# Attention start-up on eight cores: the last chunk's norm moved ahead of older steps, the first softmax bound taken over three query tiles, seven norms put one per attention pair

## What was changed

The first bound covers three tiles (chunks 0 to 2). Its VectorE and ScalarE steps run in rounds 6 and 7, and its matmul runs within chunk 7's projection. On VectorE the reductions `kred(5)`, `qred(4)` and the query copy of chunk 5 (half of it goes to ScalarE) leave the place ahead of `norm(7)`. `scores(0)` no longer waits for `negB`. The squares `ksq` 6, 7 and `qsq` 5, 6, 7 are made by GpSimd into tiles of their own. Two of those five were ScalarE's before. On TensorE `knope(6)` follows `scores(0)`, and the last seven norms (`k` 5 to 7, `q` 4 to 7) stand one per attention pair, at pairs 6 to 11 and 20.

```diff
+        ksqL = {6: at("ksqL6", ...), 7: at("ksqL7", ...)}
+        qsqL = {r: at(f"qsqL{r}", ...) for r in (5, 6, 7)}
...
-        FEW, EARLY = 5, 8
+        FEW, EARLY = 3, 8
-        BOUND_BANK = (1, 6)
-        NORM_BANK = {("q", r): 6 if r == 7 else 4 for r in range(NCH)}
+        BOUND_BANK = (7, 6)
+
+        LATE = {6: ("q", 4), 7: ("k", 5), 8: ("q", 5), 9: ("k", 6), 10: ("q", 6), 11: ("k", 7), 20: ("q", 7)}
+        NORM_BANK = {("q", r): 4 for r in range(4)}
+        NORM_BANK.update({("k", r): 7 for r in range(5)})
+        NORM_BANK.update({what: 6 if k_ == 20 else 7 - 2 * (k_ % 2) for k_, what in LATE.items()})
...
@@ GpSimd
+                p.wait_ge(pe1, c("pe1", "x", 31))
+                qsquare(5)
                 p.wait_ge(pe1, c("pe1", "T", NCH - 1))
                 p.memset(ap3(zt, 0, [[S, P], [P, 32]]), 1.0).then_inc(pool1, 1)
                 c.up("pool1", "z")
+                ksquare(6)
+                qsquare(6)
+                ksquare(7)
+                qsquare(7)
... the three steps that make wuvb
-                qsquare(6)
-                ksquare(7)
-                qsquare(7)
...
@@ TensorE
+                def late(k):
+                    what, r = LATE[k]
+                    if what == "k":
+                        knorm(r)
+                    else:
+                        qnorm(r)
...
@@ round r of 8
                     if r >= 1:
                         turn(r - 1)
+                    if r == 7:
+                        bound(0)
                     main(r, 3)
                     if r >= 2:
                         qturn(r - 2)
+                    if 2 <= r < 7:
                         knorm(r - 2)
-                    if r >= 3:
+                    if 3 <= r < 7:
                         qnorm(r - 3)
-                    if r >= 1:
+                    if 1 <= r < 7:
                         knope(r - 1)
...
@@ scores(0)
-                        e.wait_ge(dve1, c("dve1", "negB", 0))
+                        e.wait_ge(dve1, c("dve1", "z", 6))
+                        e.wait_ge(dve1, c("dve1", "cqT", 6))
...
+                scores(0)
+                knope(6)
                 uq(6)
-                bound(0)
-                scores(0)
                 turn(7)
                 values(0)
                 qturn(6)
                 scores(1)
-                knorm(6)
                 scores(2)
                 knope(7)
-                qnorm(5)
                 values(1)
+                scores(3)
                 uq(7)
-                scores(3)
                 values(2)
                 scores(4)
-                qturn(7)
                 values(3)
                 scores(5)
+                qturn(7)
                 values(4)
-                knorm(7)
                 scores(6)
                 values(5)
-                qnorm(6)
                 scores(7)
+                late(6)
                 values(6)
                 scores(8)
+                late(7)
...
-                    if k == 20:
-                        qnorm(7)
+                    if k in LATE:
+                        late(k)
...
@@ VectorE, after the rounds
-                    if r >= 2:
+                    if 2 <= r < 7:
                         qcopy(r - 2)
                         kred(r - 2)
-                    if r >= 3:
+                    if 3 <= r < 7:
                         qred(r - 3)
-                bound_of(0)
+                    if r == 6:
+                        bound_of(0)
+                bound_spread(0)
                 norm(7)
                 qrope(6)
                 turned(7)
                 qcopy(6)
-                kred(6)
-                qred(5)
...
                 unnormed(0)
                 qrope(7)
+                unnormed(1)
                 qcopy(7)
-                unnormed(1)
-                kred(7)
                 unnormed(2)
-                qred(6)
+                late(6)
+                late(7)
                 unnormed(3)
...
+                    if k > EARLY and k - 1 in LATE:
+                        late(k - 1)
...
@@ ScalarE, after the rounds
-                root(0)
...
-                rstd(7)
+                exps(0)
                 queries(6)
-                exps(0)
-                ksquare(6)
-                qsquare(5)
                 qcopy(6)
                 exps(1)
                 keys(7)
                 exps(2)
                 queries(7)
                 exps(3)
+                exps(4)
                 qcopy(7)
```

More of the change, by code:

```diff
@@ L207, in _write @@
         wuvf = at("wuvf", 8 * CKV, F32, R_W)
+        ksqL = {6: at("ksqL6", D, BF16, o_ + 4096 * 2), 7: at("ksqL7", D, BF16, o_ + 4096 * 4)}
+        qsqL = {r: at(f"qsqL{r}", D, BF16, o_ + 4096 * (2 * r - 9)) for r in (5, 6, 7)}
         Wp = [at(f"wp{h}", D, BF16, R_W + 4096 * h) for h in range(H)]
@@ L419, in ksquare @@
                     p.wait_ge(dve1, c("dve1", "kr", r))
-                    p.wait_ge(pe1, c("pe1", "kn2", r - 1))
                     k_ = Kf[:, r * D:(r + 1) * D]
-                    p.tensor_tensor(ksq[:], k_, k_, op=ALU.mult).then_inc(pool1, 1)
+                    p.tensor_tensor(ksqL[r][:], k_, k_, op=ALU.mult).then_inc(pool1, 1)
                     c.up("pool1", "ksq", r)
@@ L426, in qsquare @@
                     p.wait_ge(act1, c("act1", "qc", r))
-                    p.wait_ge(dve1, c("dve1", "qT", r))
-                    p.wait_ge(pe1, c("pe1", "qn", r - 1))
-                    p.tensor_tensor(qsq[:], Q4[r][:], Q4[r][:], op=ALU.mult).then_inc(pool1, 1)
+                    if r > 5:
+                        p.wait_ge(dve1, c("dve1", "qT", r))
+                    p.tensor_tensor(qsqL[r][:], Q4[r][:], Q4[r][:], op=ALU.mult).then_inc(pool1, 1)
                     c.up("pool1", "qsq", r)
+                p.wait_ge(pe1, c("pe1", "x", 31))
+                qsquare(5)
                 p.wait_ge(pe1, c("pe1", "T", NCH - 1))
@@ L528, in knope @@
                     e.wait_ge(dve1, c("dve1", "zT", r))
+                    if r and r != 6:
+                        e.wait_ge(dve1, c("dve1", "qT", r - 1))
                     if r:
-                        e.wait_ge(dve1, c("dve1", "qT", r - 1))
                         e.wait_ge(act1, c("act1", "qc", r - 1))
@@ L537, in uq @@
                     e.wait_ge(dve1, c("dve1", "kr", r))
-                    if r:
+                    if 0 < r < 6:
                         e.wait_ge(dve1, c("dve1", "kred", r - 1))
-                    if r >= 2:
+                    elif r == 6:
+                        e.wait_ge(dve1, c("dve1", "negB", 0))
+                    elif r == 7:
+                        e.wait_ge(dve1, c("dve1", "qrope", 6))
+                    if 2 <= r < 6:
                         e.wait_ge(dve1, c("dve1", "qred", r - 2))
@@ L558, in knorm @@
                 def knorm(r):
-                    e.wait_ge(dve1, c("dve1", "qrope", r))
-                    e.wait_ge(*((act1, c("act1", "ksq", r)) if r < 7 else (pool1, c("pool1", "ksq", r))))
+                    if r < 5:
+                        e.wait_ge(dve1, c("dve1", "qrope", r))
+                    elif r == 5:
+                        e.wait_ge(dve1, c("dve1", "qT", 7))
+                    else:
+                        e.wait_ge(dve1, c("dve1", "kred", r - 1))
+                    e.wait_ge(*((act1, c("act1", "ksq", r)) if r < 6 else (pool1, c("pool1", "ksq", r))))
                     for g in range(NKV):
-                        i = e.matmul(bank(7)[32 * g:32 * g + 32, :], onesb[:, 0:32], ksq[:, g * 512:(g + 1) * 512],
-                                     start=True, stop=True)
+                        i = e.matmul(bank(NORM_BANK["k", r])[32 * g:32 * g + 32, :], onesb[:, 0:32],
+                                     (ksq if r < 6 else ksqL[r])[:, g * 512:(g + 1) * 512], start=True, stop=True)
                     i.then_inc(pe1, 1)
@@ L567, in qnorm @@
                 def qnorm(r):
-                    e.wait_ge(*((act1, c("act1", "qsq", r)) if r < 6 else (pool1, c("pool1", "qsq", r))))
-                    if r < 6:
+                    if r < 4:
                         e.wait_ge(dve1, c("dve1", "kr", r + 2))
-                    elif r == 6:
-                        e.wait_ge(act1, c("act1", "uq", 7, 0))
+                    elif r == 4:
+                        e.wait_ge(dve1, c("dve1", "qrope", 7))
+                    elif r < 7:
+                        e.wait_ge(dve1, c("dve1", "qred", r - 1))
                     else:
                         e.wait_ge(dve2, c("dve2", "ot", 3))
+                    e.wait_ge(*((act1, c("act1", "qsq", r)) if r < 5 else (pool1, c("pool1", "qsq", r))))
                     for g in range(NKV):
-                        i = e.matmul(bank(NORM_BANK["q", r])[32 * g:32 * g + 32, :], onesb[:, 0:32], qsq[:, g * 512:(g + 1) * 512],
-                                     start=True, stop=True)
+                        i = e.matmul(bank(NORM_BANK["q", r])[32 * g:32 * g + 32, :], onesb[:, 0:32],
```

(43 more changed lines are left out.)

## The program it belongs to

```python
cq = _t5_layer_norm(x @ w_dq, gamma_q)               # x: (2, 4096, 2048)
q = cq @ w_uq                                        # 16 heads: 96 plain + 32 rotated
ckv_kr = x @ w_dkv                                   # 128 latent + 64 for the rotated key
ckv = _t5_layer_norm(ckv_kr[..., :CKV], gamma_kv)
k_rope = _rope(ckv_kr[..., CKV:][:, None, :, :])
kv = ckv @ w_ukv                                     # 4 key heads of 64 + values of 256
...
scores = jnp.einsum('bgrqd,bgkd->bgrqk', qg, k_states) / jnp.sqrt(dqk)
scores = jnp.where(causal, -jnp.inf, scores)
attn = jax.nn.softmax(scores, axis=-1)
out = jnp.einsum('bgrqk,bgkv->bgrqv', attn, v_states)
...
x = _layernorm(x + out.reshape(...) @ w_o)
x = _layernorm(x + ffn(x))                           # two ternary-weight matmuls, squared ReLU
```

## Baseline

| What | Value |
|---|---|
| median of 3 runs | 1058.21 us |
| fastest run | 1056.94 us |
| profiled execution: time, span | 1058.54 us, 1057.0 us |
| PE busy | 963.0 us (91%) |
| DVE busy | 678.1 us (64%) |
| ACT busy | 476.1 us (45%) |
| POOL busy | 264.8 us (25%) |
| spans of the 8 cores | 1051.4 to 1057.0 us |
| mean granted TensorE clock of the cores | 0.980 to 0.989 |

### Its profile

One profiled execution on the slowest core, in us unless ns is written; L12 is line 12 of the kernel. 1 busy time (PEld: TensorE's weight loads), 2 busy tenths in 40 slices (PEclk: granted clock), 3 DMA queues, 4 the chain that ended last, 5 costly groups with the idle time before them and its releaser, 6 DMA issues.

```text
span 1057.0 us, 16751 instructions; the slowest of 8 cores (1051.4 to 1057.0 us)
## 1 busy us (share of the span) xinstructions
PE 963.0 (91%) x5248; PEld 464.4 (44%) x5248; DVE 678.1 (64%) x989; ACT 476.1 (45%) x544; POOL 264.8 (25%) x140
## 2 busy tenths in 40 slices
PE   2677768898999999999999999999999999999996
PEld 2566634343333333334444444444444444444443
DVE  1278867787767666654888865555557997442444
ACT  1056677788998999994253111111111641000001
POOL 2455543122222122200010032222223224422200
PEclk9999979999999999999999999999999999999999
DMA  8999921788789879857778444444447714744033
GB/s 268 338 337 337 336 76 41 271 286 299 264 283 313 302 272 345 298 175 226 260 283 313 192 159 160 159 159 142 146 152 261 257 45 172 261 152 149 19 160 159
DMA packets 34498, 233.32 MB, mean 221 GB/s; under 512 B 3952, under 2 KB 4976, under 8 KB 6768
## 3 DMA queue, kind: packets, MB, share of 16 engines
q1 hardware_dynamic: 31536, 220.72, 59.8%
q10 hardware_dynamic: 2736, 10.49, 2.8%
q0 software_dynamic: 144, 1.05, 0.3%
HBM read 219.65 MB, written 12.58 MB: 220 GB/s over the span
## 4 chain that ended last, share of the span: by engine, by line
PE 67%; DVE 11%; DMA 11%; issue 6%; ACT 2%; POOL 2%; DVEq 0%; SPq 0%; ACTq 0%; POOLq 0%
PE ps L803 18%; PE ps L890 16%; PE ps L624 11%; DMA ring<-x_pc 10%; PE ps L648 10%; PE ps L860 4%; PE ps L749 3%; PE ps L664 3%; DVE ring L1154 2%; DVE sc L1195 1%; ACT e L1429 1%; POOL xT L415 1%; DVE hTi L1259 1%; DVE y L1181 1%; DVE yt L1181 1%
## 5 line engine op out<-in xcount | busy, mean ns | idle before, releaser
L1429 ACT ACTIVATE e<-ps,negB 128x1024 bf16<-128x1024 f32 (+2 forms) x288 | 289.1, 1043 | 39.1 <-PE ps L624 26.8
L469 POOL TENSOR_SCALAR wq<-ring 128x2048 bf16<-128x2048 int32 x64 | 127.1, 1996 | 408.6 <-DVE ring L1154 200.1
L803 PE MATMUL ps<-xqA,wq 128*128 128x512 bf16 x1024 | 222.0, 379 | 0.7 <-ACT xqA L1462 0.7
L624 PE MATMUL ps<-q,kf 128*128 128x512 bf16 (+1 forms) x576 | 166.4, 364 | 17.1 <-ACT e L1429 11.2
L890 PE MATMUL ps<-wq,hT 128*128 128x512 bf16 x768 | 165.9, 379 | 0.0
L648 PE MATMUL ps<-e,zt 128*128 128x512 bf16 (+1 forms) x576 | 162.9, 365 | 3.1 <-ACT e L1429 2.6
L803 PEld LDWEIGHTS ps<-xqA,wq 128*128 128x128 bf16 x1024 | 100.1, 98 | 120.8 <-issue 1.1
L1493 ACT ACTIVATE rl<-ps 128x512 f32<-128x512 f32 x64 | 38.2, 597 | 179.3 <-PE ps L803 163.5
L458 POOL CAST wob<-ring 128x2048 bf16<-128x2048 f32 x32 | 61.1, 1911 | 223.6 <-DMA ring<-wo_pc 99.7
L890 PEld LDWEIGHTS ps<-wq,hT 128*128 128x128 bf16 x768 | 75.1, 98 | 90.6
L749 PE MATMUL ps<-wp,q 128*128 128x512 bf16 x512 | 112.3, 379 | 0.0
(11 more groups left out here) (159 smaller groups left out, 991.4 us busy)
## 6 DMA issues: line engine op xcount, KB each, us to landing
ring<-w_pc SPq DMA_DIRECT2D x128, 1024.0 KB, 6.9
ring<-x_pc SPq DMA_DIRECT2D x32, 1024.0 KB, 14.4
ring<-wo_pc SPq DMA_DIRECT2D x32, 1024.0 KB, 9.5
out_own<-y SPq DMA_DIRECT2D x7, 1024.0 KB, 4.2
y<-x_own SPq DMA_DIRECT2D x5, 1024.0 KB, 8.2
y<-x_dram ACTq DMA_DIRECT2D x4, 1024.0 KB, 8.9
x_dram<-yt ACTq DMA_DIRECT2D x3, 1024.0 KB, 13.4
yt<-x_own SPq DMA_DIRECT2D x2, 1024.0 KB, 23.6
```

The lines of the kernel that those rows point to most:

```text
L469: p.tensor_scalar(wq[n % 8][:], ringi[SLOT[("wf", n)]][:], 1.0, -1.0, op0=ALU.min, op1=ALU.max).then_inc(pool4_, 1)
L624: i = e.matmul(ps[:, at0 + o_:at0 + o_ + w], Kf[:, ko:ko + P], rhs, start=True, stop=not p_.diag)
L803: i = e.matmul(bank(bnk), wq[n % 8][:, k % 4 * 512 + b * P:k % 4 * 512 + (b + 1) * P], ap3(xqA, half * 4 * D + k * P, [[OWN * D, P], [D, 4 ...
L1429: a.activation(E[k % 3][:, 0:p_.width], ps[:, at0:at0 + p_.width], AF.Exp, scale=CSC, bias=negB[:, p_.n:p_.n + 1]).then_inc(act2, 1)
```

## Forecast, written ahead of the run

The prediction took no engine as full at the start, but a chain of short steps between VectorE, ScalarE and TensorE as the limit; 3.4 + 1.5 - 0.5 = 4.4 us off 1058.2 gave 1053.8 us, range 1048.5 to 1058.5.

## On the chip

Change in run time: +0.35%.

The changed kernel is slower: 1061.74 us (median of 12 runs) beside 1058.62 us for the kernel before (12 runs). The ratio is 1.0035, with a 95% interval of 1.0024 to 1.0046. Some executions of every kernel are longer while some of their cores are granted a lower clock: five of these 24 are left out of the ratio (without them the medians are 1061.58 and 1057.76 us), and as milder ones remain in the ratios of the experiments, their table also gives means over the runs in which no core was granted under 0.972.

The account below looks back on a forecast made before the run.

Parts of the forecast that it names:

- The norm starts 3.4 us sooner: At the start-up, on VectorE: chunk 7's norm would start right behind the last projection, about 3.4 us sooner.
- The whole chain of chunk 7 moves with the norm: Behind chunk 7's norm: its transposes, keys and queries would come sooner along with it, by the same 3.4 us.
- The first scores did leave the chain: Before attention: the first scores and exponentials, which waited for the bound until 138.03 us, would no longer stand in chunk 7's chain.
- ScalarE gets 2.8 us free, 1.5 of it counts: On ScalarE, nearly full: two squares of 1.90 us leave, a half-tile copy of about 1 us comes; 1.5 us counted as gain.
- The moved reductions cost 0.5 us: On VectorE, busy 8.47 us of 10: seven reductions of 0.69 us move later, with 0.5 us taken back for them.
- no matmul is saved: In the whole kernel: the change would save no matmul or reduction; seven reductions would only move later.
- The way named for the other side: Pairs 8 to 11: TensorE held by late squares and reductions; two stops of 3 us would give about 1060 us.
- late squares from GpSimd: At pairs 8 to 11: TensorE, working in order, might wait for GpSimd's five squares of 3.60 us each.
- the change stays within 2%: Whole kernel: chance 0.98 for within 2%, 0.01 for faster by over 2%, 0.01 for slower by over 2%.
- nothing is lost or won in the 866 us behind: Behind the start: what follows is bound by TensorE, so the 4.4 us gain would stay to the end.

## Afterwards

### Why the prediction was wrong

The forecast was 1053.8 us, a gain of 4.4 us; the kernel got slower, by a ratio of 1.0035 (1061.58 beside 1057.76 us, 3.8 us more).

Attention works through 160 pairs of score tiles, each with an exponential on ScalarE. Times of stretches below are medians over the eight cores of one trace each. "Cast" is GpSimd's cast of the last piece of x, from whose start the times of the start-up are counted.

**The main cause** is what now stands between pair 7 and the first product of the output weights. That stretch takes 33.10 us, where the kernel before takes 29.12: 4.0 us lost, at a granted clock of 1.00 in both. Two things were put into it. Six norms of keys and queries, which stood ahead of pair 7 before, now stand at pairs 6 to 11. And GpSimd's last work on the value weights, which ran at 143 to 147 us before, now follows the squares and runs beside a weighing step of VectorE (a product of two tiles in SBUF, ahead of the reductions), which takes 2.1 us; at its quickest it takes 0.69 us, and in the kernel before 1.6. With the four norms of pairs 8 to 11 left out, the stretch takes 29.8 to 30.1 us on six cores, where the weighing step is quick, and 31.6 us on two, where it takes 2.43 us. With all norms kept but GpSimd's work shifted, it takes 31.76 us where the step takes 0.69 us and 33.34 us where it takes 2.35 us. So of the 4.0 us, these four norms are 1.5 to 1.8 us, the slow weighing step is up to 1.3 us (against one of 0.69 us; what the step of 1.6 us costs the kernel before was not measured), and 0.9 us lies at pairs 7 to 9 with the two norms of pairs 6 and 7, which no run took out alone. Of what the norms cost, about 1.4 us are their matmuls, as an estimate from 0.33 to 0.40 us per norm in the chain of waits. With the same reductions one step earlier on VectorE, 1.45 us of the stretch came back, of which a weighing step 0.4 us shorter is a part.

The start did not pay for this. In the trace of the changed kernel the exponential of pair 7 came 29.9 us behind the cast, 1.0 us sooner than before; in two other kernels with that same start (one with the late reductions a step earlier on VectorE, one without the four norms) it came at 31.3 and 31.4 us, later than the 30.9 us before.

**"The norm starts 3.4 us sooner"** failed, and it was the largest term of the sum. The norm of the last chunk did move to the front of VectorE's order, but its input came later: the last projection ended 6.7 us behind the cast's start, instead of 3.7, so the norm started only 0.3 us sooner (6.8 instead of 7.1 us).

Two things led to it. The VectorE steps of the softmax bound had been moved ahead of chunk 6's norm, to a time when GpSimd casts pieces of x. One of them took 1.36 to 1.70 us instead of 0.23, the variance step of the norm behind it 1.00 to 1.66 us instead of 0.17, and both ended with a cast, on all eight cores. That made VectorE's rotation of chunk 5's queries 2.3 us late (3.9 instead of 1.7 us behind the cast's start). And the bound's matmul had been put on TensorE ahead of the last piece of x, in a PSUM bank that VectorE frees only after this rotation, and TensorE works in order. I had read from the diff where the matmul was put, but had asked neither what its bank waits for nor what the moved VectorE steps would run beside. At the pace of the kernel before, the rotation was done at 1.7 us, before the cast itself had ended (1.9 us), so this place might have held nothing; no run moved the VectorE steps back to show it. With the bound's matmul behind the projection, the projection ended at 4.7 us: 2.0 of the 3.0 us are the matmul's place, and 0.95 us stay.

No run reached the 3.4 us. With the bound's matmul behind the projection and GpSimd's first square later, the norm started 1.05 us and the transposes 0.46 us sooner than before. The exponential of pair 7 came 28.1 us behind the cast there, 2.8 us sooner than before, most of it behind the transposes.

**"The whole chain of chunk 7 moves with the norm"** failed too. The transposes of chunk 7 came 7.5 us after the norm's start, instead of 5.8. They wait for a bank that ScalarE frees when it copies chunk 6's queries, and chunk 6 was late: on the profiled slowest cores its keys' matmul started 10.8 us behind the cast's start, instead of 5.9. Of these 4.9 us, 4.0 are the late projection, and 0.9 are the copy of chunk 5's queries, which that matmul waits for: ScalarE now makes both halves one after the other (134.54 to 136.49 us), where ScalarE and VectorE made them at once (131.52 to 132.54 us). I had counted this copy only as 1 us of ScalarE's time. What was put first made the older step, on which it depends, late. Together with the held projection this is +1.3 us from the cast to the transposes, where I had forecast -3.4. The first scores did leave the chain, as forecast (134.28 instead of 138.03 us), but the first exponential did not come sooner (139.40 and 139.25 us), as ScalarE had the keys of chunk 6 ahead of it.

**"ScalarE gets 2.8 us free, 1.5 of it counts"** was oversized. With both squares back on ScalarE the stretch from the transposes to exponential 7 was 0.5 us longer (16.0 instead of 15.5 us). ScalarE had been waiting for TensorE there: a busy share of 8.5 us in 10 did not make it the limit. The stretch did get 2.3 us shorter by the change, but by another thing: it is the one from which norms were taken away, and in which an exponential now stands ahead of a query copy. No run separated these two. The granted clock is not it (0.87 before, 0.83 after).

**"The moved reductions cost 0.5 us"** was the term mis-sized most: behind pair 7, 4.0 us were lost. I had priced the reductions on VectorE, but not the norms' matmuls on TensorE, as "no matmul is saved", and not the wait for a reduction that stands behind a slow step. The row I priced them by was also the wrong one: VectorE is busy 8.47 us of 10 from 180 to 190 us, but the norms and their reductions went to between 156 and 169 us, where it is busy 5.11 us (150 to 160) and 5.60 us (160 to 170) of 10. It was not full there. And six norms moved, not seven: the one at pair 20 had stood there before.

**The way named for the other side**, TensorE held at pairs 8 to 11 until VectorE's reductions free the banks, giving 1060 us, is a large part of what happened: two waits of 1.35 us instead of 3 us, plus the matmuls. It deserved to be in the range, which ended at 1058.5 us. Its other half, late squares from GpSimd, did not happen; GpSimd cost by what came behind the squares. The forecast that the change stays within 2% held, and so did the one that nothing is lost or won in the 866 us behind, to within 0.9 us.

**What makes the weighing step long** is that GpSimd works on SBUF at the same time. In the changed kernel it starts 0.33 us behind GpSimd's product of the value weights (1.90 us) and ends 0.55 us behind the end of it, on all eight cores. With the four norms left out, the step took 2.43 us on the two cores where GpSimd's product had started 0.010 us sooner; on the six where the two started within 0.003 us of each other, it took 0.69 us, and GpSimd's product 2.45 us instead of 1.90. In the kernel before it is slow as well (1.62 to 1.68 us on all eight cores), with no reduction behind it that TensorE wants; what it costs there was not measured. The Trainium skill, "SBUF — State Buffer", section "SBUF: two separate sides", says that VectorE and GpSimd share a pair of SBUF ports as an exclusive lock: whichever starts first has it for the whole instruction, and the other fully blocks. It names VectorE's operations in a two-port mode, and those with two SBUF inputs while GpSimd reads SBUF. By that rule, the trace agrees for the weighing step, which has two such inputs, and it agrees in both directions. The small steps of the norm and the bound lengthened in the same way (0.17 us became 3.60 us beside a square of 3.60 us that had started 0.03 us sooner), but no view shows whether they run in a two-port mode.

What stays open: the parts above rest on the stretches of one trace each, eight cores. As times of the whole kernel, six variants of the changed kernel took 0.5 to 4.0 us more than the kernel before, uncertain by 0.4 to 1.1 us, and the changed kernel itself was not timed beside them. That the norms and reductions cost less in their old place is argued from TensorE's waits there and not shown. Whether both repairs together (bound behind the projection with the square later, reductions one step up) would beat the kernel before was not tried, nor were the bound's VectorE steps moved away from the casts, nor GpSimd's value weights put back ahead of the squares.

### What to carry to other kernels

When work is moved off a stretch, price it by what its new place was doing: where TensorE does not wait, a matmul costs its full time, and its reduction the wait for the bank. Read the busy shares at the place it goes to, and not from the nearest row at hand. When an instruction is put ahead of another on an in-order engine, list everything it waits for, its PSUM bank's last reader included, before counting what the move frees. And with casts, squares or products given to GpSimd, look at which VectorE steps on SBUF will run beside them, since moving either engine by a fraction of a microsecond turned a step of 0.69 us into one of 2.43, and one of 0.17 us into one of 3.6. Such a loss shows as a longer step and not as idle time, so compare each step with the shortest of its kind.

### What had not been expected of the hardware

- VectorE's `tensor_scalar` over 128x5 f32 in SBUF, usually 0.17 us, took 3.60 us beside GpSimd's `tensor_tensor` of 3.60 us, on seven of eight cores in one kernel and four of eight in another. In the changed kernel GpSimd's squares between 142 and 159 us slowed none of the VectorE steps beside them on the core whose timeline was read; all of these read PSUM, such as the query copy of 0.69 us at 144.40 us.
- Two such small steps took 1.0 to 1.7 us on all eight cores of the changed kernel, between 117 and 126 us, while GpSimd cast the last pieces of x (1.89 us each), and ended within 0.03 us of the cast's end. In the trace of the kernel before, the one that stands there takes at most 0.38 us. This made chunk 6's norm late and so held the start, as told above; no run took it away.
- The blocking goes both ways: GpSimd's product of 1.90 us took 2.45 us where VectorE's weighing step of 0.69 us had begun within 0.003 us of it, on six cores; on the two where the product had begun 0.010 us sooner, it took 1.90 us and the step 2.43 us.
